# Extra matmuls ahead of the drives of steps 33 to 63, and tile 0's statistics one step later

## What was changed

A filler is a bf16 matmul of 128x512 into the drive bank that the drive's own matmuls overwrite right after it; its result is never read. Steps 33 to 37 get three each ahead of the drive, steps 38 to 63 one each. `STATS_AT` and the entries behind it for tile 0 (index 0) move one step later, and so does `SLOTS_FROM`.

```diff
+def fillers(i):
+    if i < FILL_FROM:
+        return 0
+    if i <= STEPS // 2:
+        return 1
+    if i <= SLOTS_FROM:
+        return 3
+    return 1
...
                 wait_for(pe, scanned, i - 1)
+                for _ in range(fillers(i)):
+                    nc.tensor.matmul(drive[i % 2][:, :], ident_bf[:, :],
+                                     u_rows[:, 0:CBLOCKS, :].rearrange("p q d -> p (q d)"), start=True, stop=True)
...
-STATS_AT = (32, 43, 59, 70)
-POOL_ATTN_AT = (30, 41, 58, 68)
-MID_AT = (33, 44, 61, 72)
-POOL_MID_AT = (32, 43, 60, 71)
-ENTER_AT = (34, 45, 63, 74)
-Z2_AT = (34, 46, 64, 77)
-GATE_AT = (35, 49, 65, 79)
-LOGITS_AT = (37, 50, 65, 78)
-POOL_GATE_AT = (35, 50, 67, 83)
-WEIGHTS_AT = (39, 55, 67, 81)
-COMBINE_AT = (40, 56, 69, 84)
-BIAS_AT = (40, 56, 73, 89)
+STATS_AT = (33, 43, 59, 70)
+POOL_ATTN_AT = (31, 41, 58, 68)
+MID_AT = (34, 44, 61, 72)
+POOL_MID_AT = (33, 43, 60, 71)
+ENTER_AT = (35, 45, 63, 74)
+Z2_AT = (35, 46, 64, 77)
+GATE_AT = (36, 49, 65, 79)
+LOGITS_AT = (38, 50, 65, 78)
+POOL_GATE_AT = (36, 50, 67, 83)
+WEIGHTS_AT = (40, 55, 67, 81)
+COMBINE_AT = (41, 56, 69, 84)
+BIAS_AT = (41, 56, 73, 89)
...
-SLOTS_FROM = 36
+SLOTS_FROM = 37
+FILL_FROM = 33
```

## The program it belongs to

```python
x = x + _layernorm(attn(_layernorm(x)))       # a selective scan over chunks of 64 tokens
x = x + _layernorm(ffn(_layernorm(x)))        # 8 experts of 128 -> 512 -> 128, top 2

# attn, per chunk; 64 states n for each of 128 features d:
delta = softplus(lo(xn) @ dt_proj.T + b)
h[t,d,n] = exp(delta[t,d] * A[d,n]) * h[t-1,d,n] + delta[t,d] * B[t,n] * xn[t,d]
y[t,d]   = sum_n h[t,d,n] * C[t,n]
out      = (y + x * D) @ out_proj.T
# ffn: gate = softmax(x @ w_gate.T), the best two kept as cw, the others 0
out      = sum_e cw[t,e] * (gelu(x @ W1[e] + b1[e]) @ W2[e] + b2[e])
```

## The kernel as it stood

| what | value |
|---|---|
| time, median of 3 runs | 209.53 us (209.21 to 210.54) |
| profiled execution: time, span of its slowest core | 209.48 us, 207.7 us |
| spans of cores 0 to 7 | 206.8, 204.2, 206.4, 207.7, 206.6, 203.9, 204.7, 207.4 us |
| granted clock of cores 0 to 7 | 0.798, 0.832, 0.793, 0.790, 0.797, 0.832, 0.825, 0.798 |
| busy: TensorE, VectorE, ScalarE, GpSimd | 86%, 80%, 49%, 48% |
| chain that ended last | TensorE 34%, VectorE 21%, issue 12% |

### Profiler output for the unedited kernel

One profiled execution on the slowest core, in us unless ns is written; L12 is line 12 of the kernel. 1 busy time (PEld: TensorE's weight loads), 2 busy tenths in 40 slices (PEclk: granted clock), 3 DMA queues, 4 the chain that ended last, 5 costly groups with the idle time before them and its releaser, 6 DMA issues.

```text
span 207.7 us, 3238 instructions; the slowest of 8 cores (203.9 to 207.7 us)
## 1 busy us (share of the span) xinstructions
PE 179.6 (86%) x1023; PEld 123.7 (60%) x1023; DVE 167.2 (80%) x321; ACT 102.2 (49%) x263; POOL 100.1 (48%) x94
## 2 busy tenths in 40 slices
PE   4895598858979999966989989996999699999990
PEld 1453343313354543643658867775887599999990
DVE  5469899999999899669799999999979965352323
ACT  2179596699429975404222233332213256666660
POOL 7308405867747577431545746792554563031001
PEclk9999955555555555585599999999599879999998
DMA  5002039120000068000000000000000000000000
GB/s 85 24 19 27 14 55 319 54 24 0 0 0 11 17 168 231 21 12 0 3 0 0 0 0 3 2 2 3 13 2 0 3 0 0 17 2 0 16 0 13
DMA packets 9465, 6.02 MB, mean 29 GB/s; under 512 B 2264, under 2 KB 8424, under 8 KB 9448
## 3 DMA queue, kind: packets, MB, share of 16 engines
q1 hardware_dynamic: 9448, 5.82, 11.4%
HBM read 4.96 MB, written 0.46 MB: 26 GB/s over the span
## 4 chain that ended last, share of the span: by engine, by line
PE 34%; DVE 21%; issue 12%; ACT 4%; DVEq 0%; POOLq 0%; POOL 0%; ACTq 0%
DVE state L1056 9%; PE h_bank L858 7%; PE drive L778 6%; PE y_bank L871 6%; DVE term L1072 5%; PE misc L820 5%; PE c_rows L797 3%; ACT decay L615 3%; PE drive L871 2%; PE drive L858 1%; DVE attn_shift L1094 1%; PE c_rows L858 1%; DVE ffn_acc L1143 1%; DVE gate_p L1116 1%; PE misc L838 1%
## 5 line engine op out<-in xcount | busy, mean ns | idle before, releaser
L528 POOL TENSOR_TENSOR y_acc<-y_acc,term 128x512 f32<-128x512 f32 x56 | 71.1, 1272 | 37.8 <-DVE term L1072 37.4
L1056 DVE TENSOR_TENSOR_SCAN state<-decay,drive 128x512 f32<-128x512 f32 x64 | 77.6, 1213 | 4.2 <-PE drive L778 3.4
L778 PE MATMUL drive<-b_spread,u_rows 128*128 128x128 bf16 x256 | 55.1, 406 | 9.6 <-DVE state L1056 5.9
L649 ACT ACTIVATE hidden<-h_bank,late 128x128 f32<-128x128 f32 x96 | 30.7, 364 | 50.4 <-PE h_bank L858 50.1
L615 ACT ACTIVATE decay<-delta,a_neg 128x252 f32<-128x252 f32 (+1 forms) x88 | 45.4, 591 | 9.1 <-DVE state L1056 7.4
L778 PEld LDWEIGHTS drive<-b_spread,u_rows 128*128 128x128 bf16 x256 | 33.8, 154 | 23.6 <-DVE state L1056 15.2
L1072 DVE TENSOR_TENSOR term<-state,c_rows 128x512 f32<-128x512 f32 x56 | 37.2, 664 | 0.0
L858 PE MATMUL h_bank<-z2T,w_up 128*128 128x128 f32 x192 | 34.8, 308 | 0.0
L797 PE MATMUL c_rows<-c_sb,chunk_rows 12*128 12x512 bf16 (+1 forms) x64 | 32.5, 507 | 1.2 <-DVE term L1072 1.2
L858 PEld LDWEIGHTS h_bank<-z2T,w_up 128*128 128x128 f32 x192 | 27.8, 208 | 5.5 <-issue 3.1
L871 PE MATMUL y_bank<-w_down,hidden 128*128 128x128 f32 x192 | 27.1, 287 | 1.2 <-DVE ffn_acc L1143 0.8
(11 more groups left out here) (153 smaller groups left out, 173.3 us busy)
## 6 DMA issues: line engine op xcount, KB each, us to landing
w_up<-in_W SPq DMA_DIRECT2D x1, 2048.0 KB
w_down<-in_W SPq DMA_DIRECT2D x8, 256.0 KB
b_spread<-b_rep SPq DMA_DIRECT2D x48, 8.0 KB
x_in<-in_x SPq DMA_DIRECT2D x2, 128.0 KB, 3.2
out<-z_tok SPq DMA_DIRECT2D x4, 64.0 KB, 1.6
c_parts_dram<-cb_part SPq DMA_DIRECT2D x2, 96.0 KB, 2.4
c_sb<-c_parts_dram SPq DMA_DIRECT2D x6, 32.0 KB
late<-in_late SPq DMA_DIRECT2D x1, 160.5 KB, 3.7
```

The costliest lines, as they stand in the source:

```text
L528: nc.gpsimd.tensor_tensor(sums, sums, term[:, a % TERM_RING, :, :], ALU.add).then_inc(term_added, 1)
L649: nc.scalar.activation(hidden[:, unit % HIDDEN_RING, :], up_bank(unit)[:, 0:P], ACT.Gelu, bias=b_up[:, e, k:k + 1]).then_inc(hidden_ready, 1)
L778: last = nc.tensor.matmul(to[:, n, :, :], u_rows[:, h * HBLOCKS + q, :], b_spread[k][:, :, q, first:first + GROUP], start=True, stop=True)
L1056: nc.vector.tensor_tensor_scan(state[:, i % STATE_RING, :], decay[:, decay_slot(h, g), w, :, :].rearrange("p n t -> p (n t)"), drive[i % 2 ...
```

## Forecast, written ahead of the run

VectorE was taken to bound from 104 to 165 us, with TensorE close behind. The terms -0.2 - 1.2 + 0.9 + 0.8 - 1.5 summed to about -1.2 us: 208.3 us, range 205.2 to 211.4.

## Timing with the edit

Run time went up by 1.3%.

The changed kernel takes 212.68 us (median of 4 runs, 211.63 to 212.81) against 209.75 us, a ratio of 1.0128 with a 95% interval of 1.0071 to 1.0186: it is slower by 1.3%, outside the range of the prediction. The spans of its cores 0 to 7 are 209.4, 209.9, 209.3, 209.6, 208.1, 209.3, 210.8 and 211.0 us. The granted clock, as a mean over the span, went up on every core (0.830 to 0.854; before 0.790 to 0.832), and yet every core spans 1.5 to 6.1 us more.

A forecast was written before the change was run, and what follows sets the result against it.

The forecast's parts named there:

- moving the statistics into VectorE's idle time: Behind scan 33 and its product: 1.21 + 0.66 us go into VectorE's idle; net of fillers, 0.2 us gained.
- the three fillers of step 33: Ahead of drive 33: at most 0.60 us each at half clock, 0.38 at full; projection starts about 1.3 us later.
- the clock held in steps 34 to 40: Fillers of steps 34 to 37 fill TensorE's pauses, steps run at VectorE's pace at full clock: 1.2 us won.
- VectorE bounds from 104 to 165 us: VectorE nearly always busy there, scans wait for drives only 2.0 us in 4 times, TensorE close behind.
- The later slots: At the end, where TensorE is full: two more expert units there, 0.9 us lost.
- The single fillers: Twenty-six, about 0.25 us of TensorE each; most falls into its slack, some 0.8 us lost.
- The prediction's way to a slower kernel: TensorE without slack beside the experts: fillers add 26 x 0.25 us, dips stay, about 213 us; slower by over 1%: 0.18.
- The later dips: Clock of 0.66 at 142 to 152 us: denser work may hold slow cores up, about 1.5 us of span won.

## Afterwards

### Why the prediction was wrong

**The measured outcome.** The kernel became slower by 1.28% (1.0071 to 1.0186), mainly because TensorE's clock fell to half at a worse place. The changed kernel holds the full clock from 90 us on, TensorE catches up with VectorE, and in step 41 it waits 1.55 us for tile 0's combine weights. On the seven of eight cores with that wait the clock falls right behind it; on core 7 it is at half from 109.2 to 116.0 us, with tile 1's projection in it (3.15 us instead of 2.05). With six more matmuls in that pause and nothing else changed, scans 41 to 45 took 11.58 instead of 14.50 us, the time went from 212.68 to 211.11 us, and its ratio to the kernel before from 1.0128 to 1.0046.

**The gain up to step 41.** Forecast: 0.2 us from moving the statistics into VectorE's idle time, net of the three fillers of step 33, and 1.2 us from the clock held in steps 34 to 40. Measured: scan 41 starts 1.25 us earlier on core 7, and counted from scan 32, up to which both kernels keep the same pace, 2.04 us are won (24.86 to 22.82 us). The forecast 1.4 us are near the 1.25 us by luck, since the two shares were wrong. With the postponement alone and no filler, core 7 took 22.56 us from scan 32 to scan 41, as did six other cores to 0.01 us, at a clock of 0.51 from 94 to 104 us. So the postponement won 2.30 us and the fillers took 0.26 us back: against that run the clock of 1.00 won 0.80 us in scans 37 to 41 (11.02 to 10.22), while the fillers cost 0.67 us between scans 32 and 33 (1.71 to 2.38) and 0.39 us in scans 33 to 37 (9.83 to 10.22). With the fillers alone that clock did not even hold (0.66 on the fastest core).

**The step that failed.** The prediction let the held clock be kept: VectorE bounds from 104 to 165 us, and its sum has no term for a new dip there. It did not ask what a TensorE that is ahead waits for next. The new dip cost 2.92 us. The kernel before waited 0.51 us for the same weights, as it came there late, and its clock stayed up; with the postponement alone, TensorE came late too, did not wait for them, and seven of eight cores had no dip behind them. The Trainium skill, "TensorE: Matmul & The Clock Gate", section "HAM oscillation — how this bites in real kernels", has a kernel whose TensorE waits between its pieces of work and starts the next one cold, paying the change of clock each time. The trace here agrees in kind, with waits of 1.55 and 0.34 us and a clock of 0.51 in the 7 us around the projection behind them. The waits of that kernel in the Trainium skill, 3 to 5 us for DMA, are longer.

**The later slots.** Forecast: 0.9 us lost, by two expert units more in the tail. Measured: 0.72 us against a core of before whose tail held a dip, but 1.8 us at full clock (45.7 us, and 43.9 with the slots put back). What the prediction did not see at all is which steps the slots land in. One step later, each expert's `down` matmuls (1.06 us) fall into even steps, and so behind the projections of steps 42 and 58. Putting the slots back took 0.85 us out of scans 41 to 45 (11.85 to 11.00, cores at full clock) and 0.45 us out of scans 54 to 59. The postponed combine itself, the first suspect for this, was cleared: with it put back scans 41 to 45 took 11.85 us at full clock, not less than 11.58, and the kernel 210.91 us, as against 211.11. Nor did the slots put back make the kernel faster: it took 211.35 us (1.0049), and in its profiled execution the slowest core had been at half clock from 96 to 106 us.

**The single fillers.** Forecast: 0.8 us lost. Measured: scans 45 to 54 take 18.02 us with them and 17.01 without, and with the fillers alone scans 54 to 59 took 14.04 us where a core of before without a dip took 13.59, so about 1.5 us in all. The prediction's way to a slower kernel was that the fillers add their full 26 x 0.25 us and the clock dips stay, about 213 us. That is near the 212.68 us by luck: its own terms add up to 215.5 us or more (209.5 - 0.2 - 1.2 + 0.9 + 6.5), the fillers cost far less, and the later dips did not stay. With the single fillers left out the kernel took 214.47 us (1.0211): on its slowest cores dips at 142 to 152 and 163 to 170 us had come back.

**The later dips.** Forecast: 1.5 us won by a held clock from 142 to 152 us. The clock held on all eight cores, and scans 59 to 63 took 10.02 instead of 11.17 us. Scans 54 to 59, which should have won 0.7 us with it (a core without the dip took 13.59 before), lost it to the single fillers and the downs behind tile 2's projection.

**The sum.** Forecast -1.2 us. Core 7: 1.25 us won up to scan 41 and 1.15 us in scans 59 to 63; 2.92 us lost in the new dip, 1.44 more in the same steps by the postponement (it was there without any filler too, and 0.85 us of it went with the slots put back), 0.76 in scans 45 to 54 with the single fillers, 0.16 in scans 54 to 59 and 0.72 in the tail: +3.6 us of span. The 1.44 us do not make the postponement of the statistics a loss: alone it shortened scans 32 to 45 on core 7 from 35.00 to 34.17 us.

**What stays open.** Why one core falls to half clock and its neighbour, with the same program, does not. With the postponement alone, seven cores spanned 206.4 to 207.6 us and one 214.0; the time is that one's. It fell to half clock during tile 1's projection (3.63 us) without having waited for the combine weights. With the combine one step earlier and six matmuls in the pause, five cores waited 0.95 to 1.18 us behind them, and the clock fell on three and held on two. The experiments show where dips are paid for, not what picks the core. Of the 1.8 us in the tail, two units at 0.45 us make half; the rest was not isolated.

### What to carry to other kernels

Matmuls that only keep TensorE's clock up move its next wait as well as its clock: look for the first place where the faster engine must wait for another one, and see what heavy work stands right behind it. Measure a filler and a move apart: here the move alone gave the early gain that the two together seemed to share. When work is postponed by a step, check which periodic work (here the down projections, every second step) then falls on the same step as a long matmul run. And on eight cores judge such a change by all cores, since the slowest one sets the time: in one kernel here the cores ranged from 204.8 to 208.0 us with one program.

### What the runs showed of the hardware

- Short waits can stand ahead of a fall of the clock: after TensorE had waited 1.55 and 0.34 us between small pieces of work, the granted clock went from 1.00 to 0.50, and stayed there for 6.8 us, in which TensorE was busy most of the time. The length of the wait does not decide it alone: 1.59 us at 95 us, on the same core, left the clock at 1.00. The Trainium skill, "TensorE: Matmul & The Clock Gate", section "Part 1: The HAM clock gate (the "warmup" mystery)", calls the throttled clock the default which activity releases; the trace agrees, as the clock came back during the 3.15 us of tile 1's projection. But rows that show TensorE busy do not tell that the clock is up: with the postponement alone, core 7's were busy 9.99 of the 10 us from 94 to 104 us, at a clock of 0.51.
- A filler of 512 columns delays the next matmul by 0.22 us at full clock (start at 105.78, next at 106.00 us) and by 0.43 us at half clock (111.69 and 112.12 us), though its row says 0.38 and 0.63 us.
- A kernel with a higher mean clock can be slower: 0.846 against 0.798 on core 7, with 3.6 us more. What counts is which work the half-clock stretches hold.
